# Natural scores instead of transposed scores in the first three segments of a sequence-parallel attention and feed-forward block

**Trace summary.** The page is one execution under the profiler, slowest core; times in us unless marked ns, Lnnn a source line. Parts: engine busy times, 40 slices in busy tenths (PEclk is TensorE's granted clock), DMA queues, the critical chain, the costliest instruction groups (busy, mean ns, idle before and its releaser), DMA issues.

```text
span 583.7 us, 11013 instructions; the slowest of 8 cores (579.3 to 583.7 us)
## 1 busy us (share of the span) xinstructions
PE 540.2 (93%) x3993; PEld 296.6 (51%) x4058; DVE 373.3 (64%) x608; ACT 355.7 (61%) x494; POOL 20.5 (4%) x31
## 2 busy tenths in 40 slices
PE   5869758998999999999999999999999999999995
PEld 2446524555544646464555646464646455554342
DVE  3468652746565776767576767677676757565374
ACT  2517847576774756567574747575756747473754
POOL 1012230100000000000000000000000000000000
PEclk9789985998999999999999999999999999999999
DMA  7999999993249356776757676767676766645546
GB/s 201 326 322 227 284 270 224 257 248 100 38 166 273 105 112 217 131 209 145 216 110 204 131 165 178 149 205 118 221 126 204 137 155 124 166 92 150 98 112 146
DMA packets 131096, 103.06 MB, mean 177 GB/s; under 512 B 107986, under 2 KB 111059, under 8 KB 131044
## 3 DMA queue, kind: packets, MB, share of 16 engines
q1 hardware_dynamic: 126164, 84.53, 57.7%
q0 software_dynamic: 4880, 17.83, 12.6%
HBM read 58.82 MB, written 16.78 MB: 130 GB/s over the span
## 4 chain that ended last, share of the span: by engine, by line
PE 84%; DMA 6%; ACT 4%; issue 2%; DVE 2%; SPq 1%; DVEq 0%; ACTq 0%
PE pd L665 37%; PE pd L377 19%; PE pd L645 10%; PE pd L466 8%; DMA Pn<-kT 4%; PE pm L492 3%; PE pm L600 3%; DMA xr_sb<-wq 2%; PE pm L549 1%; PE pm L581 1%; DVE nm L499 1%; ACT PT L587 1%; PE pmem L567 1%; PE pd L748 1%; ACT cos_b L315 1%
## 5 line engine op out<-in xcount | busy, mean ns | idle before, releaser
L665 PE MATMUL pd<-cos_b,xnT 128*128 128x512 bf16 x496 | 117.6, 383 | 2.0 <-issue 1.8
L665 PE MATMUL pd<-sin_b,xnT 128*128 128x512 bf16 x484 | 116.0, 379 | 1.7 <-issue 0.2
L499 DVE TENSOR_REDUCE nm<-pm 128x4 f32<-128x1024 f32 x64 | 78.2, 1222 | 55.2 <-PE pm L492 55.1
L507 ACT ACTIVATE Pn<-pm,nm 128x256 bf16<-128x256 f32 x208 | 81.5, 477 | 21.3 <-DVE nm L499 21.2
L665 PEld LDWEIGHTS pd<-cos_b,xnT 128*128 128x128 bf16 x512 | 48.0, 99 | 55.4 <-issue 2.4
L665 PEld LDWEIGHTS pd<-sin_b,xnT 128*128 128x128 bf16 x512 | 46.9, 98 | 53.2 <-issue 3.2
L672 ACT ACTIVATE rr<-pd 128x1024 bf16<-128x1024 f32 x32 | 32.8, 1024 | 59.4 <-PE pd L665 59.4
L645 PE MATMUL pd<-wo_b,aT 128*128 128x512 bf16 x244 | 62.2, 384 | 0.8 <-issue 0.2
L377 PE MATMUL pd<-xnT,wq_b 128*128 128x256 bf16 x512 | 60.7, 278 | 2.1 <-ACT wq_b L212 2.1
L377 PE MATMUL pd<-xnT,wk_b 128*128 128x256 bf16 x512 | 59.4, 273 | 1.1 <-DVE xnT L369 0.8
L466 PE MATMUL pd<-wv_b,xnT 128*128 128x512 bf16 x249 | 59.4, 386 | 0.8 <-issue 0.5
(11 more groups left out here) (104 smaller groups left out, 522.0 us busy)
## 6 DMA issues: line engine op xcount, KB each, us to landing
x_sb<-x SPq DMA_DIRECT2D x32, 512.0 KB, 8.3
xr_sb<-x SPq DMA_DIRECT2D x16, 1024.0 KB, 6.9
y<-xr_sb SPq DMA_DIRECT2D x32, 512.0 KB, 3.0
xr_sb<-wq SPq DMA_DIRECT2D x2, 1024.0 KB, 10.8
cos_b<-wk SPq DMA_DIRECT2D x2, 1024.0 KB, 16.9
sin_b<-wv SPq DMA_DIRECT2D x2, 1024.0 KB, 18.0
stg<-th POOLq DMA_DIRECT2D x2, 1024.0 KB, 11.9
stg<-thn POOLq DMA_DIRECT2D x2, 1024.0 KB, 12.4
```

The costliest lines, as they stand in the source:

```text
L499: T["nm", a] = m0free[0] = dve.put(lambda e: e.reduce_max(nm[:, o:o + 4], M0[:, :].rearrange("p (g c) -> p g c", c=256), axis=AX.X, negate ...
L507: t = act.put(lambda e, h=h, g=2 * bank + sl: e.activation(Pn[u][:, 256 * h:256 * h + 256], M0[:, 256 * g:256 * g + 256], AF.Exp, bias=nm[ ...
L665: t = pe.put(lambda e, kt=kt: e.matmul(Dp[k][:, 512 * half:512 * half + 512], xt[:, 256 * kt + 128 * u:256 * kt + 128 * u + 128], w_b[:, 1 ...
```

**Old kernel.**

| what | us |
|---|---|
| median of 3 runs | 585.54 |
| the profiled execution's own time | 585.63 |
| span of its slowest core (4) | 583.7 |
| spans of the eight cores | 579.3 to 583.7 |
| TensorE matmuls busy | 540.2 (93%) |
| VectorE busy | 373.3 (64%) |
| ScalarE busy | 355.7 (61%) |
| share of TensorE in the chain that ended last | 84% |
| share of DMA in that chain | 6% |

**Task.**

```python
xn = layernorm(x)
q, k, v = xn @ Wq, xn @ Wk, xn @ Wv            # per segment of 256 rows, 8 heads of 64
# for each segment in order, per head:
sq = elu(q) + 1;  sk = elu(k) + 1
att_mem = sq @ mem / (sq @ z)                  # memory of the segments before
mem = mem + sk.T @ v;  z = z + sum(sk)
att = softmax(q @ k.T / 8) @ v
out = gate * att_mem + (1 - gate) * att
# ...
y = x + out @ Wo + sqrt((xn @ cos(theta + theta_noise))**2 + (xn @ sin(phi + phi_noise))**2)
```

**Change tried.** The exponentials of natural scores, which segments 3 to 15 had, are now taken in segments 0, 1 and 2 too. There the transpose of P is done by eight TensorE transposes a quarter into M1, and a copy from M1 into PT by VectorE (even quarters) or ScalarE (odd ones). The copies of q and k, the selector rows, the shift rows and `scores_t` are gone. The orders of the first four steps are new (that of `enter` loses only `cp`).

```diff
@@ load and setup
-    T["sel"] = sp.dma(lambda e: e.dma_start(kA[64:80, :], sel_d[:, :]), d_c[2])
...
-    pool.put(lambda e: e.memset(mhl[:, :], 0.0))
...
-    def half_copies(src, dst, dslots, token, free):
...
-    def copies(b):
...
@@ q_mm, k_mm
-            act.after(t, T.get(("S", b - 2)), *T.get(("qA", b - 2), ()))
+            act.after(t, T.get(("S", b - 2)))
...
-            act.after(t, *T.get(("kA", b - 2), ()))
+            act.after(t, T.get(("S", b - 2)))
...
@@ scores
-        if a < TP:
-            return
-        act.after(T["nm", a], T.get(("PT", a - 1, j)), T["ST", TP - 1])
+        act.after(T["nm", a], T.get(("Pr", a - 1, j)))
...
@@ turn_p
+        dst = PT[:, :].rearrange("p (g n) -> p g n", n=256)[:, 8 * p:8 * p + 8, 128 * u:128 * u + 128]
+        src = Pn[u][:, 1024 * p:1024 * p + 1024]
+        if a >= TP:
+            sp.after(T["P", a, j], T.get(("AV", a - 1, u)))
+            T["PT", a, j] = T["Pr", a, j] = sp.dma(lambda e: e.dma_start_transpose(dst, src), d_p[j])
+            return
+        pe.after(T["P", a, j], m1free[0])
+        for g in range(8):
+            t = pe.put(lambda e, g=g: e.transpose(M1[:, 128 * g:128 * g + 128], src[:, 128 * g:128 * g + 128],
+                                                  ident[:, :]), sig=(g == 7))
+        T["Pr", a, j] = t
+        rows = M1[:, :].rearrange("p (g n) -> p g n", n=128)
+        if p == 0:
+            dve.after(t, T.get(("AV", a - 1, u)))
+            T["PT", a, j] = m1free[0] = dve.put(lambda e: e.tensor_copy(dst, rows), sig=True)
+        else:
+            act.after(t, T.get(("AV", a - 1, u)))
+            T["PT", a, j] = m1free[0] = act.put(lambda e: e.activation(dst, rows, AF.Identity), sig=True)
...
-    def shift_split(a):
...
-    def shift_rows(a):
...
-    def scores_t(a, q):
...
@@ attend
-        if a < TP:
-            pe.after(T["PT", a])
-        else:
-            pe.after(T["PT", a, 2 * u], T["PT", a, 2 * u + 1])
-        pe.after(T["vg", a], m0free[0])
+        pe.after(T["PT", a, 2 * u], T["PT", a, 2 * u + 1], T["vg", a], m0free[0])
...
@@ orders
-    enter = "Z2 W0a W1a G0 q0 q1 q2 q3 Z4 W2a W3d G1 Z3 k0 k1 st0 st1 k2 k3 lnsc lnsh af0 af1 cp ldx"
-    first = """t0- elk- Z3 s0 t1- Z2 st0 elq- k0 k1 s1 k2 n- k3 W4a st1 s2 W5d q0 q1 lnsc s3 q2 q3 a0 v0- v1- sh lnsh af0
-        sr a1 v2- af1 v3- elk v0 p0 v1 elq p1 t0 v2 p2 mu t1 p3 L0 cp vg- n av0 v3 av1 x0 vg F0 L1 ldx"""
-    second = """s0 q0 q1 q2 q3 st0 s1 k0 a0 k1 s2 k2 st1 k3 lnsc s3 v0 lnsh sh a1 mu af0 sr v1 p0 F1 p1 v2 elk t0 x1- elq v3
-        p2 af1 e0 n p3 e1 t1 av0 e2 e3 c0 cp ldx av1 c1 c2 vg x0 c3"""
-    third = """s0 c0 s1 c1 F2 c2 s2 st0 c3 s3 q0 q1 sh st1 q2 q3 a0 k0 k1 R0 a1 sr k2 k3 lnsc v0 mu v1 R1 v2 p0 v3 lnsh af0
-        x1- elk e0 af1 elq e1 p1 e2 p2 t0 e3 w0- w1- w2- w3- p3 ldx av0 n av1 vg F3 cp t1 x0"""
-    fourth = """w0- w1- s0 w2- w3- k0 k1 k2 k3 st0 d0= s1 elk d1= d2= z0 st1 d3= q0 q1 a0 q2 z1 lnsc q3 lnsh a1 g0= mg0= g1=
-        g2= af0 g3= s2 d0- d1- fin0= d2- d3- mg1= mu af1 av0 g0- g1- fin1= g2- ldx g3- mg0- s3 x1- R2 fin0-
-        z2 d0 d1 d2 d3 v0 v1 v2 v3 c0 mg1- c1 c2 z3 c3 w0 fin1- w1 vg t0 x0 w2 w3 n mg0 t1 e0 e1 e2 elq e3
-        g0 g1 av1 g2 ldr g3 fin0"""
+    enter = "Z2 W0a W1a G0 q0 q1 q2 q3 Z4 W2a W3d G1 Z3 k0 k1 st0 st1 k2 k3 lnsc lnsh af0 af1 ldx"
+    first = """s0 elq- t0- s1 elk- s2 t1- q0 st0 n- s3 z0 q1 q2 W4a W5d st1 z1 q3 a0 k0 k1 z2 lnsc k2 a1 lnsh k3 elq z3 af0
+        v0- v1- elk v2- v3- t0 v0 af1 vg- L0 v1 v2 F0 t1 L1 av0 mu n av1 v3 x0 vg ldx"""
+    second = """q0 s0 st0 x1- q1 q2 q3 k0 k1 a0 st1 k2 k3 s1 z0 elk z1 s2 s3 z2 lnsc lnsh v0 af0 z3 af1 t0 v1 a1 v2 F1 mu
+        av0 n v3 e0 e1 elq t1 e2 e3 x0 c0 av1 c1 c2 c3 vg ldx"""
+    third = """k0 F2 a0 x1- k1 s0 k2 k3 q0 q1 st0 q2 s1 st1 q3 z0 c0 s2 z1 c1 c2 c3 s3 e0 lnsc z2 R0 e1 e2 a1 R1 elk lnsh
+        e3 elq v0 v1 z3 av0 v2 af0 mu t0 af1 n v3 av1 w0- w1- w2- x0 t1 w3- vg F3 ldx"""
+    fourth = """w2- w3- s0 z0 w0- w1- st0 x1- d0= d1= d2= d3= k0 s1 z1 k1 k2 k3 q0 q1 mg0= a0 q2 q3 st1 lnsc a1 g0= g1= g2=
+        s2 mu g3= lnsh af0 c0 fin0= c1 c2 c3 d0- af1 mg1= av0 d1- fin1= d2- d3- mg0- R2 s3 g0- elk fin0- g1-
+        g2- g3- v0 v1 v2 v3 mg1- x0 d0 d1 z3 z2 d2 fin1- d3 w0 w1 mg0 w2 w3 e0 elq ldx e1 e2 n t0 t1 e3 g0
+        fin0 vg g1 av1 g2 ldr g3"""
```

More of the change, by code:

```diff
@@ L87, in build_nc @@
     id_d = nc.inline_tensor(np.eye(128, dtype=bf), "identd").ap()
[L88 to L92, removed]
     zin = np.zeros((1, 4, 65), dtype=bf)
@@ L116, in build_nc @@
     Pn = [sbt(f"Pn{u}", [128, 2048], BF16) for u in range(2)]
-    qA, kA = Pn
     eq = sbt("eq", [128, 1024], BF16)
@@ L139, in build_nc @@
     nm = sbt("nm", [128, 16], F32)
-    mhl = sbt("mhl", [128, 160], BF16)
     rz = sbt("rz", [128, 8], F32)
@@ L162, in build_nc @@
     d_y = [[slot(f"d_y{i}{u}") for u in range(2)] for i in range(2)]
-    d_q = [slot("d_q0"), slot("d_q1")]
-    d_k = [slot("d_k0"), slot("d_k1")]
     d_c = [slot(f"d_c{i}") for i in range(4)]
@@ L421, in k_mm @@
             T["ek", b] = dfree[k] = act.put(lambda e: e.activation(ek[:, :], Dp[k][:, :], AF.Exp), sig=True)
-    def copies(b):
-        if b >= TP:
-            return
-        T["qA", b] = half_copies(qT[b % 2], qA, d_q, T["qT", b], T.get(("ST", b - 1)))
-        T["kA", b] = half_copies(kT[b % 2], kA, d_k, T["kT", b], T.get(("ST", b - 1)))
     def k_elu(b):
@@ L709, in fstream @@
             fnoise(7)
-    ops = {"sh": ("a", shift_split), "sr": ("a", shift_rows), "mu": ("a", mem_update), "elq": ("b", q_elu), "elq-": ("a", q_elu), "elk-": ("a", k_elu),
-           "elk": ("b", k_elu), "cp": ("b", copies), "n": ("b", sk_natural), "vg": ("b", v_gate),
+    ops = {"mu": ("a", mem_update), "elq": ("b", q_elu), "elq-": ("a", q_elu), "elk-": ("a", k_elu),
+           "elk": ("b", k_elu), "n": ("b", sk_natural), "vg": ("b", v_gate),
            "n-": ("a", sk_natural), "vg-": ("a", v_gate), "lnsc": ("c", ln_scale), "lnsh": ("c", ln_shift), "ldx": ("c2", load_x), "ldr": ("f1", load_xr)}
@@ L716, in build_nc @@
         ops[f"s{n}"] = ("a", scores, n)
-        ops[f"p{n}"] = ("a", scores_t, n)
         ops[f"z{n}"] = ("a", turn_p, n)
```

**Forecast.** TensorE was taken to bound the kernel from 107 us on, the transfer to cause the loss before: 9.0 us idle plus 3.4 and 2.6 us of clock, 15 us, of which 11 gained, giving 574.5 us, range 566 to 584 us.

**After the run.** Change in run time: -0.6%.

The changed kernel takes 582.08 us (median, 582.02 to 582.38) against 585.79 us for the kernel before on the same chip: a ratio of 0.994, with a 95% interval of 0.9922 to 0.9957. It is faster by 3.7 us, where 11 were forecast, and 582.08 us lies inside the stated range. In some executions of a kernel one die shows a lower clock and the time is longer; every time and ratio given here is of the others.

A forecast was written before the change was run, and what follows sets the result against it.

The forecast's parts named there:

- the sum: Between 73 and 107 us: 9.0 us of TensorE idle plus 3.4 and 2.6 us of lowered clock, in all 15 us.
- The loss lies in the transfer; 15 us in all: Before 107 us: segment 1's q and k copies, landing 20.87 us after issue, hold up its transposed scores; removal frees 15 us.
- half clock: TensorE between 73 and 107 us: granted clock 0.50, then 0.78, after idling; priced at 3.4 and 2.6 us.
- 3.7 us a quarter, which fits between the projections: M0 held through scores, maximum and exponentials, 15 us a segment; fits between projections, normally not setting a step's length.
- ScalarE some 4 us more per segment: ScalarE loses four 1.03 us exponentials and a shift row, gains 16 of 0.477 us and two copies of about 1 us.
- the feed-forward weights: Waiting for them, with ScalarE's extra work and sines, keeps part of the 15 us, leaving 11 us gained.
- From 107 us on the TensorE sets the time: From 107 us the TensorE is busy almost without a break, and its work per segment hardly changes with the diff.
- The way to the other side: Longer quarter chain loses 3 us in each of three steps, weights no sooner, clock falls: about 592 us; slower 0.13.

**Why the prediction was wrong in size.**

The forecast was faster, by 11 us, to 574.5 us. Measured were 3.7 us. The direction was right, partly by luck: the transfer alone, worth 1.6 us, would not have made up for the 4 to 5 us that the longer hold of a PSUM tile costs, and the new orders, without which the scheme was 24 us slower than the kernel before, had no term in the sum.

**Main cause.** The forecast put 15 us on a transfer whose removal alone is worth 1.6 us, and nothing on the longer hold of M0, which costs some 4 to 5 us. Given buffers of their own in the kernel before, the copies of segment 1 no longer held anything up, and the kernel took 583.8 us instead of 585.4. In the changed kernel each quarter of scores holds the only M0, the PSUM tile of the scores, through scores, maximum and exponentials, 3.74 us. With the exponentials no longer waiting for the maximum and VectorE's reduction kept beside them, a quarter took 2.06 us and the changed kernel 576.8 us instead of 582.1: 5.2 us. By estimate about a fifth of that is not the link, since four exponentials without the maximum as an operand take 1.21 us instead of 1.57. With the link out the change gained 8.6 us; what it gains beyond the 1.6 us of the transfer comes with the new orders and the work left out, which no run separates.

**"The loss lies in the transfer; 15 us in all."** This step failed. The sum took 9.0 us of idle time and 6.0 us of half clock between 73 and 107 us for the price of one wait, because the chain of waits ran through the DMA. A chain names only what came last. By estimate the shift rows would have let the transposed scores begin at 82.95 us, and the transfer let them begin at 84.80; behind them stood ScalarE's cosines with two table loads, 6.5 us. These stayed when the transfer's wait was gone, and the TensorE waited for them as before.

**The clock.** 6 us of the sum were the half clock. With idle matmuls in the gaps of the changed kernel the granted clock went from 0.66 to 0.91 (34 to 54 us) and from 0.50 to 0.94 (85 to 95 us), and the time did not fall (584.0 us). But the idle matmuls take time themselves: of the changed kernel's cores, the two at 0.50 from 85 to 95 us took 36.8 and 36.9 us for step 1, the six at 0.77 to 0.84 took 35.0 to 35.4. So the low clock has a price there of about 1.5 to 1.9 us, an estimate from these cores; it comes with the waits, and the change, which left the clock at 0.50 on its slowest core, won none of it back in that stretch. From 95 to 107 us the clock was 0.93 on that core instead of 0.78.

**"3.7 us a quarter, which fits between the projections."** This step failed too. The size was right (3.74 measured), but the forecast gave the hold of M0 no price. The first scores of segment 0 come at 33 us in the changed kernel, when no projection is ready to stand between (q of segment 1 begins at 45.6 us); in step 1 the projections of q and k are used up at 79 us and three quarters are still to come. Step 1 began 4.3 us later. Put between the projections as the old orders have it, the same scheme took 609.3 us: there the exponentials queue behind ScalarE's other work, and the TensorE waits 19 us for them from 34 to 140 us. The new orders are what makes the scheme no slower than before; the forecast had given them no term.

**"ScalarE some 4 us more per segment."** Its busy time rose by 3.5 us over all three segments. The 48 exponentials added 18.6 us (100.1 less 81.5), since those in a row overlap, four in 1.57 us and not 4 times 0.477; and there are seven table loads of 1.28 us instead of nine. That the feed-forward weights would keep a large part of the gain was not seen: the runs that left them as they were, but took the maximum out of the link, came to 574.5 and 576.8 us. ScalarE's load was a little smaller in these two runs, so they alone don't clear it; in the changed kernel it was idle for 13.9 us from 30 to 125 us, waiting for the maximum.

**"From 107 us on the TensorE sets the time."** Nearly: from 107 to 140 us the kernel before still had 3.9 us idle (some of it matmuls missing from the records) and the changed one 1.3, and step 2 became 3.3 us shorter, a gain that the sum did not have.

The way to the other side was mis-added: 3 us in each of three steps makes 594.5 us, not 592.

What remains open: how the 27 us between old and new orders divide over the steps, whether VectorE's load takes the 2.3 us between the runs with the maximum beside the chain and without any, and how the 5.2 us divide between ScalarE's waiting for VectorE and VectorE's own waiting for the scores.

**What to carry to other kernels.**

Before a wait is priced by the idle time around it, look up when everything else that the waiting instruction needs was there, and what follows it in the queues: here a transfer of 20.87 us was 1.85 us later than the next input. A scheme that lets one PSUM tile be held through two engines needs an order of its own, and is to be judged with it. Price the time the tile is held, and not only the work of the engines: here the hold cost some 4 to 5 us, while the busy times of VectorE and ScalarE rose by 3.5 us each. To test a link, take the link out and leave the work, and look whether the work did stay the same; here the exponentials became shorter. Where a clock differs between cores of one run, compare the cores before building fillers.

**What the runs showed of the hardware.**

An earlier issue does bring an earlier landing while the DMA engines are full (share 1.0 and more): the copies issued at 51 to 55 us took 8 to 19 us, those issued at 61 to 64 us up to 20.9 us.

A granted clock raised from 0.50 to 0.94 by idle matmuls gained no time where other engines were waited for; yet between cores of one execution of the changed kernel, the two at 0.50 from 85 to 95 us took 1.5 to 1.9 us longer for that step than the six at 0.77 to 0.84.

Four exponentials of 128x256 in a row took 1.57 us with the maximum as an operand for the bias, and 1.21 us without.
